# Attention inside an eight-batch language tower: the fourth q/k projection is interleaved with the raw scores of the first quad

**Profiler page.** One profiled execution on the slowest core, in us unless ns is written; L12 is line 12 of the kernel. 1 busy time (PEld: TensorE's weight loads), 2 busy tenths in 40 slices (PEclk: granted clock), 3 DMA queues, 4 the chain that ended last, 5 costly groups with the idle time before them and its releaser, 6 DMA issues.

```text
span 5633.6 us, 70424 instructions
## 1 busy us (share of the span) xinstructions
PE 4594.5 (82%) x21145; PEld 2069.0 (37%) x21145; DVE 3869.5 (69%) x6490; ACT 2136.8 (38%) x2850; POOL 2362.7 (42%) x1541
## 2 busy tenths in 40 slices
PE   3878888788887888878887888878888787887886
PEld 2315333163332634226341353415433163331633
DVE  2597655976569774786739875497755976559763
ACT  0253253523444234442435325253253522435233
POOL 2195213941158311773118631195212942149311
PEclk7878899788987889878897789978798788987888
DMA  4242322513134041441224332242322414235042
GB/s 142 105 169 77 72 70 80 174 53 78 61 118 164 32 69 68 140 151 43 41 80 158 122 64 43 80 165 91 72 55 86 172 59 80 62 108 176 32 68 87
DMA packets 187460, 530.56 MB, mean 94 GB/s; under 512 B 22566, under 2 KB 66954, under 8 KB 179658
## 3 DMA queue, kind: packets, MB, share of 16 engines
q1 hardware_dynamic: 178650, 501.57, 29.3%
q0 software_dynamic: 8368, 23.73, 1.3%
HBM read 457.32 MB, written 67.11 MB: 93 GB/s over the span
## 4 chain that ended last, share of the span: by engine, by line
PE 41%; issue 17%; POOL 17%; DVE 15%; DVEq 4%; ACT 3%; DMA 2%; SPq 1%; POOLq 0%; ACTq 0%
POOL buf_scan L725 11%; PE ps L1135 6%; DVE part_max L1810 5%; PE ps L1328 5%; PE ps L1414 4%; PE ps L1361 3%; PE ps L1396 2%; POOL xT L706 2%; PE ps L1089 2%; PE ps L1264 2%; PE ps L1286 2%; DVE buf_du L1699 2%; PE ps L1203 2%; DVE exp_bn L1690 2%; DVEq L1692 1%
## 5 line engine op out<-in xcount | busy, mean ns | idle before, releaser
L725 POOL TENSOR_TENSOR buf_scan<-buf_scan,buf_decay 128x1024 f32<-128x1024 f32 x512 | 1196.1, 2360 | 220.2 <-DVE buf_scan L1675 220.2
L1810 DVE TENSOR_REDUCE part_max<-ps 128x1 f32<-128x512 f32 (+3 forms) x1216 | 729.3, 654 | 194.0 <-PE ps L1364 121.2
L913 ACT ACTIVATE ps<-buf_delta,neg_a 128x1024 f32<-128x1024 f32 x512 | 572.5, 1118 | 680.6 <-DVE buf_scan L1675 676.5
L997 ACT ACTIVATE buf_decay<-ps 128x1024 f32<-128x1024 f32 (+2 forms) x640 | 590.3, 939 | 565.2 <-PE ps L1396 562.6
L1178 PE MATMUL ps<-buf_scan,ident 64*64 64x512 f32 x4096 | 749.0, 814 | 37.1 <-POOL buf_scan L725 36.1
L1168 PE MATMUL ps<-w_v,pick_state 96*128 96x512 bf16 x1024 | 416.0, 498 | 332.9 <-DVE xT L1656 175.1
L782 POOL TENSOR_SCALAR_AFFINE_SELECT buf_decay<-buf_decay 128x256 f32<-128x256 f32 (+1 forms) x384 | 183.7, 483 | 1003.2 <-ACT buf_decay L997 1001.9
L1675 DVE TENSOR_TENSOR_SCAN buf_scan<-ps,xT 128x1024 f32<-128x1024 f32 x256 | 580.2, 2276 | 24.6 <-ACT ps L913 23.1
L1675 DVE TENSOR_TENSOR_SCAN buf_scan<-ps,xn 128x1024 f32<-128x1024 f32 x256 | 580.5, 2275 | 19.1 <-ACT ps L913 15.0
L1168 PEld LDWEIGHTS ps<-w_v,pick_state 96*128 96x128 bf16 x1024 | 68.8, 105 | 923.7 <-DVE xn L1656 372.0
L693 POOL DMA_INDIRECT w_stream<-sorted_out_dram,slot x72 | 68.6, 953 | 739.2 <-DMA sorted_out_dram<-buf_scan 718.1
(11 more groups left out here) (237 smaller groups left out, 7604.1 us busy)
## 6 DMA issues: line engine op xcount, KB each, us to landing
buf_decay<-c_rows_dram SPq DMA_DIRECT2D x512, 512.0 KB, 4.1
qk_parts<-buf_delta SPq DMA_DIRECT2D x32, 768.0 KB, 3.5
buf_u<-qk_parts SPq DMA_DIRECT2D x192, 128.0 KB, 5.6
buf_delta<-in_c_trig SPq DMA_DIRECT2D x9, 2048.0 KB, 9.0
buf_decay<-sorted_h_dram SPq DMA_DIRECT2D x9, 1920.0 KB, 8.0
sorted_out_dram<-buf_scan SPq DMA_DIRECT2D x27, 640.0 KB, 3.3
w_stream<-in_w_moe SPq DMA_DIRECT2D x8, 2048.0 KB, 9.9
w_stream<-w_sorted SPq DMA_DIRECT2D x8, 2048.0 KB, 7.7
```

The costliest lines, as they stand in the source:

```text
L725: nc.gpsimd.tensor_tensor(scan[:, k % RING, :], scan[:, k % RING, :], c_rows[:, k % RING, :], ALU.mult).then_inc(read_out.sem, 1)
L913: nc.scalar.activation(decay[decay_slot(k)], delta[:, c, :], ACT.Exp, scale=neg_a[:, n, c:c + 1]).then_inc(decay_ready.sem, 1)
L997: nc.scalar.activation(probs_view(n % PROBS, cols, heads), heads_view(2 + 2 * (n % SLOTS), cols, heads), ACT.Exp, scale=float(DH) ** -0.5) ...
L1810: nc.vector.tensor_reduce(part_max[:, i, s0 // HALF, heads[0]:heads[-1] + 1], raw_view(bank, cols, heads), AX_X, ALU.max)\
```

**Timings so far.**

| | before |
|---|---|
| time, median of 3 runs | 5649.46 us (5649.17 to 5656.19) |
| the profiled execution's own time | 5635.32 us |
| its span | 5633.6 us |
| busy: TensorE, VectorE, GpSimd, ScalarE | 82%, 69%, 42%, 38% |
| chain that ended last: TensorE, issue, GpSimd, VectorE | 41%, 17%, 17%, 15% |
| of that chain: maxima of raw units (L1810), projections (L1328), raw matmuls (L1361) | 5%, 5%, 3% |
| mean granted TensorE clock | 0.846 of full speed |

**Task.**

```python
def attn(x, W_qkv, W_o):                 # D = 256, 16 heads of 16
    q, k, v = split(x @ W_qkv)           # x: [8, 1024, 256]
    q, k = rope(q, k)
    att = einsum('bhtd,bhsd->bhts', q, k) / sqrt(16) + causal_mask
    y = einsum('bhts,bhsd->bhtd', softmax(att), v)
    return y.reshape(B, T, D) @ W_o
```

**Modification.** Ahead of the raw units TensorE waits for three turned projections instead of four. The fourth is multiplied in four pieces (a half of the tokens, straight or swapped), after raw units 3, 6, 9 and 12 of the first quad. VectorE turns it after the reduction of raw unit 15 and makes the remainder for its split after unit 18. The wait for all eight turned products moves ahead of the "rows" unit, which uses banks 0 and 1 again.

```diff
+BETWEEN = (3, 6, 9, 12)
+TURN_LAST, SPLIT_LAST = 15, 18
@@ TensorE
+                def project_part(n, bank, half, swap):
+                    for c in range(DC):
+                        last = mm(ps[:, bank + 2 * swap + half, :], w_qk[:, c, 2 * n + swap, :],
+                                  xT[:, c, 1 + half * HALF:1 + (half + 1) * HALF],
+                                  start=(c == 0), stop=(c == DC - 1))
+                    if half == swap == 1:
+                        last.then_inc(qk_mm.sem, 1)
...
                 pe.wait_ge(v_ready.sem, v_ready.at(b, 1))
-                project(3, 0, 6)
-                pe.wait_ge(qk_turned.sem, qk_turned.at(b, 8))
+                pe.wait_ge(qk_turned.sem, qk_turned.at(b, 6))
...
                     elif kind == "rows":
+                        if g == 0:
+                            pe.wait_ge(qk_turned.sem, qk_turned.at(b, 8))
...
-                for unit in FIRST:
+                for k, unit in enumerate(FIRST):
                     side_unit(*unit)
+                    if k in BETWEEN:
+                        project_part(3, 0, BETWEEN.index(k) // 2, BETWEEN.index(k) % 2)
@@ VectorE
-                for n in range(4):
+                def turn_heads(n):
...
+                def split_heads(n):
                     dve.wait_ge(part_high.sem, part_high.at(b, n + 1))
                     tt(plain[:, n % 2, :], plain[:, n % 2, :], parts[:, n % 2, 0, :],
                        ALU.subtract).then_inc(part_rest.sem, 1)
+                for n in range(3):
+                    turn_heads(n)
+                    split_heads(n)
...
-                for unit in FIRST:
+                for k, unit in enumerate(FIRST):
                     side_unit(*unit)
+                    if k == TURN_LAST:
+                        turn_heads(3)
+                    if k == SPLIT_LAST:
+                        split_heads(3)
```

More of the change, by code:

```diff
@@ L1326, in project @@
                             pe.wait_ge(xT_ready.sem, xT_ready.at(b, 12))
[L1327 to L1331, removed]
+                        project_part(n, bank, half, swap)
                 project(0, 0, 0)
```

**Effect.** The changed kernel takes 5789.75 us (median of 4 runs, 5788.5 to 5791.72) against 5652.75 us for the kernel before on the same chip.

A forecast was written before the change was run, and what follows sets the result against it. The prediction held the kernel bound by a chain: quads through DRAM, VectorE's raw reductions, maxima placed before the first score. 15 us lost per batch, say 13 after the clock, make 105 us over eight batches: 5755 us, range 5690 to 5800.

The forecast's parts named there:

- The gain can only be small, since quad 0 itself lands just before the old start of the raw units.: Start of the raw scores: from 644.5 to near 641.8 us, when quad 0's placement lands, about 2.7 us sooner per batch.
- VectorE turns the fourth projection after its sixteenth reduction, so quad 1 is issued some 18 us later.: Raw stretch: VectorE reaches its sixteenth unit near 659.5 us, then turns the projection; quad 1's placement issues near 669.5, not 651.76.
- The DMA block moves whole, and the maxima land behind it.: DMA queue: fourth store and placements of quads 1 and 2, about 24 us, shift 18 us, ending near 694, maxima behind.
- 15 us a batch, less what TensorE's clock may give back, say 13.: Landing of the maxima: behind 694 us instead of near 678.7, 15 us per batch, about 13 after TensorE's clock; 105 us in all.
- The other side: fast pieces, and maxima that pass the queued quads, 5630 us.: TensorE runs pieces fast, maxima pass queued quads, VectorE's filled idle time counts: 2.5 us a batch, 5630 us; faster 0.04.

**Why the prediction had the side and the cause, and sized the loss too small.**

The main cause of the measured outcome: the change turns the fourth q/k projection 16.5 us later in each batch, so its store and the placements of quads 1 and 2 start and end some 17 us later, and the maxima of quad 0, for which the first score matmul of the batch waits, sit behind them in SyncE's order. The first score comes 17.54 us later, eight times that is 140 us, and 137.0 us were measured. This is shown from both sides. Holding back the fourth store alone, in the kernel before, cost 131 us, with the raw stretch (the 38 raw units of quad 0 and VectorE's reductions of them) unchanged. Taking quad 1 and the maxima out from behind that store, in the changed kernel, left 49 us. The two costs come to more than 137 us together because they overlap: the longer raw stretch runs while the transfers are late anyway.

- *The gain can only be small, since quad 0 itself lands just before the old start of the raw units.* It held, and the size was off: 2.7 us a batch were forecast, 1.27 were measured for the first raw matmul. With nothing but the wait for the fourth turning moved, in the kernel before, the first raw matmul came 2.2 us sooner and the kernel was not measurably faster (ratio 1.0005, 0.9994 to 1.0015), as VectorE was not free to reduce sooner.
- *VectorE turns the fourth projection after its sixteenth reduction, so quad 1 is issued some 18 us later.* Measured: 17.02 us. TensorE's thirteen units and four pieces did pace that stretch; VectorE waited 2.46 us for the fifth unit. With the fourth projection multiplied in one go ahead of the raw units, in the changed kernel, the turning began 6 us sooner and 37 of the 137 us were gone. That the size came so close is partly luck, as two errors offset each other: the raw units began 1.5 us later than forecast (12.62 us after VectorE began to turn the third projection, not 11.15), and the thirteen units and four pieces took 13.2 us (646.74 to 659.92), not the 16.6 of the forecast.
- *The DMA block moves whole, and the maxima land behind it.* It held for the block of the fourth store and the placements of quads 1 and 2: it ended near 697.5 us, and the first score began at 699.78 after a wait of 5.94 us for the maxima. The Trainium skill's page "DMA: Bandwidth & Descriptors", section "Queues, rings and completion order", states that each DMA engine consumes the descriptors of a ring in ring order; the trace agrees, with 15.3 us from the first of the maxima's four 6 KB issues to the score, behind two queued quads, against 5.3 us before.
- *15 us a batch, less what TensorE's clock may give back, say 13.* This is the term that was mis-sized; at the first score it measured 17.5. The 15 set the end of the block after the change (694) against the landing of the maxima before it (678.7). But before the change, too, the first score came some 2.3 us behind the end of the block (676.5 to 678.77), as it did after it (697.5 to 699.78), so the whole 17 us of the block carry over. The 2 us taken off for the clock are shown by no run. The granted clock did rise in the raw stretch, from 0.50 before (644.54 to 670 us) to 0.84 on the mean while the pieces ran (646.74 to 662 us), but the first score waited for a DMA all the same.
- *The other side: fast pieces, and maxima that pass the queued quads, 5630 us.* It fell on its second half. Three of the four pieces did run fast (1.9 us each), but the maxima did not pass the quads. When SyncE's order put them ahead of quad 2 in the changed kernel, 53 us came back, and the rest stayed with quad 1 and the raw stretch.

The raw stretch itself ends 6.2 us later. That is hidden in the changed kernel, and it is what remains (5.7 us at the first score, 49 us in all) once quad 1 and the maxima no longer stand behind the late store.

**What to carry to other kernels.**

When a step is moved into a stretch in which another engine waits, follow what the step feeds: here the filled wait was worth nothing, and the results of the moved step were the head of a queue on which a small, urgent transfer came last. Look at the order in which one engine issues its transfers: in the kernel before, the four small maxima were issued behind quad 2, whose first matmul comes only at 710.22 us, 31 us after the first score. With the maxima ahead of it, and no other edit, the kernel was 16 us faster (ratio 0.9972); the traces put about half of that down to the order itself, and the rest goes with a fourth projection that was quicker in more batches, for a reason that stays open. In the changed kernel, where the quads were late, the same order gave back 53 us.

**What the runs showed of the hardware.**

The placements keep the DMA engines at nine tenths or more, and yet move far less than the stores beside them. In the DMA view of the changed kernel from 621.5 to 649.5 us (slices of 0.7 us), the second store runs at up to 395 GB/s, the quad that follows at 111 to 146 GB/s for most of its time, and the third store again at 392:

```profile
DMA  0005993000000998007999999999999999999300
GB/s 0 0 0 208 386 386 143 0 0 0 0 0 23 383 395 322 0 0 208 205 135 143 135 111 141 141 126 135 146 120 129 141 141 117 179 392 392 138 0 0
```

Packets of 2 KB carry both (384 of them the 0.79 MB of the first store, 535 the 1.10 MB that the quad moved from 635 to 643 us). Each placing DMA writes only 16 partitions of a stack, each store reads all 128. The Trainium skill's page "SBUF — State Buffer", section "Door 1: The DMA port swizzle", lists 104 GB/s as measured for partitions 0 to 15 and 328 for all 128, for transfers of 1 MiB. The trace points the same way, with somewhat more. That the partitions are the reason is not shown: the direction differs as well, and a placement with another spread over the partitions was not tried. Reading from DRAM is not slow by itself, though. The load of `w_stream` from DRAM into all 128 partitions, in packets of 16 KB, ran at 382 to 492 GB/s from 593.2 to 597.4 us of the same trace (589 to 601 us in slices of 0.3 us):

```profile
GB/s 0 0 0 0 0 0 0 0 0 137 546 0 164 109 437 382 382 382 492 382 492 382 437 437 437 437 437 382 109 0 55 0 0 0 0 0 0 0 0 0
...
w_stream<-w_sorted SPq DMA_DIRECT2D x1, 2048.0 KB, 8.0
```

It is the low rate that makes the block 25 us long: two quads are 24 DMAs of 128 KB, 3.1 MB, which take some 23 us at 137 GB/s, the mean from 676 to 697 us.

TensorE's granted clock moved between its two levels while the pieces ran. After 12.71 us without a matmul the first raw units ran at 0.50, the level of 1.2 GHz (646.74 to 649.27 us). While the first piece ran it was 0.59 on the mean (649.27 to 652.3), and the piece took 3.17 us; then it was 1.00, the level of 2.4 GHz (652.3 to 662 us, TensorE busy for 9.40 of 9.70 us), and the next three pieces took 1.93, 1.93 and 1.88 us. In the kernel before, where TensorE had the raw units alone (busy for 21.93 of 25.46 us), it stayed at 0.50. The sixteen matmuls of the fourth projection ahead of them took 8.80 us at 0.81 in the first batch of the kernel before, and 7.11 us at 1.00 in that of the kernel before with the maxima ahead of quad 2.
